# Decoder kernel: a second pass six quarters behind, the context chain through TensorE, spread ternary weights, and moments by GpSimd in the stages ahead

## The chip, the cores and the metric

One NeuronCore of one Trainium2 chip. The metric is the device time of one execution in microseconds, median of three. PE is TensorE, DVE VectorE, ACT ScalarE, POOL GpSimd, SP the engine whose queue issues the transfers.

## What is computed

Two decoder layers over 128 sequences of 64 tokens of width 128, with a context of width 96:

```python
x = x + L0_attn(layernorm(x))          # 16 heads, softmax, relative bias, layernorm of the output
x = x + L0_xattn(layernorm(x), ctx)    # attention to the context, projection
x = x + L0_ffn(layernorm(x))           # 128 -> 64, each of the 64 through its own 16 ReLUs, -> 128
x = x + L1_attn(layernorm(x))          # causal, 16 heads, ALiBi, projection
x = x + L1_xattn(layernorm(x), ctx)    # BitNet: ternary weights, int8 activations (see below)
x = x + L1_ffn(layernorm(x))           # 16 experts, top 2, and 2 shared ones, SiLU gate
```

A BitNet product rounds its input to int8 with one scale for the whole tensor, and its weights to -1, 0, 1:

```python
w_scale = max(mean(abs(W)), 1e-5); qW = sign(W) * (abs(W) > 0.5 * w_scale)
i_scale = max(max(abs(x)), 1e-8) / 127; qx = clip(round(x / i_scale), -128, 127)
out = qx @ qW.T * (w_scale * i_scale) + b
```

L1_xattn runs the context through two of them (d2v, img), the text through one (txt), two attention blocks (att0, att1), and then a network 256 -> 512 -> 128 (f1, ReLU, f2).

## The kernel before, in words

The 8192 tokens are 64 tiles of 128 (`x[:, t, :]`), or 16 groups of 512. The kernel is a row of stages. Each is a block in which every engine has its own instruction stream, and engines meet only by semaphores; between blocks stands a barrier of all engines. The stages are: load; `mean_and_rstd` ln1; `attention` for a0 and x0 together (128 steps of a tile); ln3; `shrink_ffn`; ln4; `attention` a1 (64 steps); ln5; `bitnet` (its input scale, the text product, attention, input scale, and `bit_ffn` in two passes); ln6; `experts`.

**`mean_and_rstd`** turns the statistics `st6` that VectorE took of each tile in the stage ahead into `mean`, `rstd` and `nmr` of all 64 tiles: eight operations of VectorE, a square root by ScalarE, and six filler products by TensorE. The stage behind it normalises its first two groups at once (VectorE, in `shrink_ffn` group 1 by ScalarE) and leaves the rest to GpSimd (`normalise`).

**`shrink_ffn`**. A step takes one group through a pipeline by lags: turn (1), shrink (2), expand (4), gather (5), down (7). `gather` of a group waits for `copy_gT` of the group before, the first operation of VectorE's step. `beside(s)` puts other work at the end of VectorE's step: sums of absolute weights, the largest absolute context, at step 12 (W_AT) the scales of the weights through a transposition by TensorE, from step 14 the ternary weights (`ternary`, a comparison and a second operation), two a step in the order d2v, img, txt, att0, att1, f1, f2, and at step 19 (C_AT) the scale of the context. In steps 12, 13, 19 and 20 TensorE waits with `down` until VectorE has read the transposed column (`across_read`).

**`attention` a1**. A step: TensorE scores tile t into banks 0 to 3 (`score`), VectorE subtracts the row maxima (`shift`), TensorE transposes them (`turn_p`), ScalarE takes exponentials, TensorE mixes (`mix`), VectorE divides (`finish`), TensorE turns and projects, VectorE adds to x (`update_x`) and takes statistics. `score` of the next tile waits for the subtraction. Beside it runs the context chain, one chunk of 512 tokens a step: ScalarE rounds, GpSimd quantises, three steps later TensorE multiplies and ScalarE moves, then VectorE takes the largest absolute value. Round n = 0 (d2v) begins at step 0, n = 1 (img) at 24, n = 2 (quantised image, averages) at 48. Between two rounds, at step 20 or 44, VectorE reduces to one column (`amax`), GpSimd reduces that over the partitions (`partition_all_reduce`), and three steps later VectorE makes the scales (`ctx_scale`).

**`bit_ffn`, second pass**. A group has four quarters c. TensorE makes the hidden quarter (`hidden`, four banks), ScalarE takes the ReLU into `hf`, GpSimd (c = 0) and VectorE (c = 1 to 3) quantise into `hq` (two groups deep), TensorE multiplies back (`down(g, j)`, whose j = 0 waits for all four quantised quarters and for the update two groups earlier), VectorE updates x and takes statistics. TensorE's order is hidden(s, c), down(s - 1, c): four quarters behind.

**`experts`**. At step s the gates of group s are made, and `down` of group s - 1. Routing goes by octets q of two groups: `shift(q)` on VectorE, `exps(q)` on ScalarE, `route(q)` on VectorE (some twenty small operations), `turn_comb(q)` on TensorE behind the first quarter of group 2q. At step 1 ScalarE's order is: its SiLUs, `copy_ht` of groups 4 and 5, `exps(1)`. `copy_ht(5)` waits for a turn that TensorE does behind `down(0)`.

## Time and profile before

| | us |
|---|---|
| median of three runs | 1504.85 (1499.22 to 1508.99) |
| profiled execution, its own time | 1503.69 |
| its span on the core | 1501.9 |
| busy PE, DVE, ACT, POOL | 1347.3, 1173.6, 827.1, 572.9 |

The busy times are sums over the whole span; each stage has its own limit, so they have to be read by stage.

### The profile page before, as it was taken

The numbers are of one execution on the slowest core, as the hardware profiler recorded it, in microseconds if no ns is written. First come the engines' busy times: TensorE is split into PE (matmuls) and PEld (weight loads), VectorE is DVE, ScalarE is ACT, GpSimd is POOL, SyncE is SP. The second block draws the span as 40 slices with busy tenths as digits, with TensorE's granted clock in tenths as the row PEclk, the third lists the DMA queues.
The fourth block names the chain that finished last, engine by engine and source line by source line (L and its number), as shares of the span: only waits on it lengthen the run. The fifth ranks groups of instructions, "written<-read, shape, count | busy, mean of one in ns | idle before, by whom it ended". The sixth has DMA issues, their size and how long they took to land. (4 is left out here: it accounts for less than half of the span.)

```text
span 1501.9 us, 44997 instructions
## 1 busy us (share of the span) xinstructions
PE 1347.3 (90%) x18399; PEld 902.0 (60%) x18454; DVE 1173.6 (78%) x2473; ACT 827.1 (55%) x1338; POOL 572.9 (38%) x651
## 2 busy tenths in 40 slices
PE   4999999999999979987999999976885577899998
PEld 1777777677777743333777777753661244566665
DVE  5788888988888878985888888976898775566564
ACT  1566766675555437763775775635873473333331
POOL 1355566633223038703653654520457113221100
PEclk9999999999999979999999999967997898999999
DMA  6112201110110000000100000000000002224433
GB/s 258 21 20 60 64 19 21 20 21 18 20 20 17 16 1 2 1 1 5 20 16 16 17 17 17 16 2 1 3 4 1 0 2 58 59 72 101 115 73 100
DMA packets 25531, 49.27 MB, mean 33 GB/s; under 512 B 7408, under 2 KB 8432, under 8 KB 24688
## 3 DMA queue, kind: packets, MB, share of 16 engines
q1 hardware_dynamic: 25328, 46.40, 12.7%
q8 instruction: 148, 2.42, 0.7%
q14 instruction: 55, 0.45, 0.1%
HBM read 29.59 MB, written 4.72 MB: 23 GB/s over the span
## 5 line engine op out<-in xcount | busy, mean ns | idle before, releaser
L510 DVE TENSOR_REDUCE sb_ring<-banks 128x16 f32<-128x1024 f32 x192 | 234.1, 1219 | 54.5 <-PE banks L256 35.1
L414 ACT ACTIVATE sb_ring<-banks 128x1024 f32<-128x1024 f32 x192 | 196.5, 1024 | 139.9 <-PE banks L280 136.6
L513 DVE TENSOR_TENSOR sb_ring<-banks,sb_ring 128x1024 f32<-128x1024 f32 x192 | 235.1, 1224 | 6.6
L304 PE MATMUL banks<-sb_ring 128*64 128x18 f32 x6144 | 215.2, 213 | 2.6 <-DVE sb_ring L525 2.6
L304 PEld LDWEIGHTS banks<-sb_ring 128*64 128x64 f32 x6144 | 196.8, 139 | 32.9 <-issue 32.7
L280 PE MATMUL banks<-sb_pack_first,sb_ring 128*128 128x128 f32 x1536 | 209.7, 280 | 3.3 <-ACT sb_ring L408 1.8
L280 PEld LDWEIGHTS banks<-sb_pack_first,sb_ring 128*128 128x128 f32 x1536 | 171.5, 142 | 52.0 <-issue 49.2
L672 POOL TENSOR_SCALAR sb_ring<-sb_x,sb_mean,sb_rstd 128x128 f32<-128x128 f32 x120 | 94.8, 794 | 214.8 <-PE banks L216 214.8
L256 PE MATMUL banks<-sb_G,sb_ring 32*64 32x256 f32 x3072 | 133.0, 402 | 6.9 <-DVE sb_ring L513 4.9
L756 POOL TENSOR_SCALAR sb_G<-sb_G 128x512 bf16<-128x512 f32 (+1 forms) x48 | 92.1, 1918 | 70.0 <-ACT sb_G L485 68.3
L1707 ACT ACTIVATE sb_ring<-banks 128x512 f32<-128x512 f32 x80 | 47.8, 597 | 127.5 <-PE banks L1656 127.5
L926 ACT ACTIVATE sb_G<-banks,sb_pack_rest 128x512 f32<-128x512 f32 x128 | 88.7, 779 | 40.4 <-PE banks L851 39.0
L1771 DVE TENSOR_TENSOR sb_G<-banks,sb_ring 128x512 f32<-128x512 f32 x80 | 55.2, 691 | 58.6 <-PE banks L1657 32.4
L256 PEld LDWEIGHTS banks<-sb_G,sb_ring 32*64 32x64 f32 x3072 | 45.2, 130 | 90.4 <-issue 54.9
L1806 POOL TENSOR_SCALAR sb_ring<-sb_x,sb_mean,sb_rstd 128x128 f32<-128x128 f32 x56 | 45.1, 818 | 123.4 <-PE banks L1633 123.4
L1656 PE MATMUL banks<-sb_G,sb_pack_rest 128*128 128x512 f32 x160 | 84.8, 612 | 0.8 <-DVE sb_G L1771 0.8
L1071 POOL TENSOR_SCALAR sb_ring<-sb_x,sb_mean,sb_rstd 128x128 f32<-128x128 f32 x56 | 55.3, 998 | 76.6 <-PE banks L834 76.6
L1657 PE MATMUL banks<-sb_G,sb_pack_rest 128*128 128x512 f32 x160 | 83.0, 601 | 0.0
L408 ACT ACTIVATE sb_ring<-banks 64x512 f32<-64x512 f32 x96 | 60.8, 633 | 31.3 <-PE banks L240 29.4
L1664 PE MATMUL banks<-sb_pack_rest,sb_G 128*128 128x128 f32 x640 | 74.2, 274 | 2.6 <-DVE sb_G L1764 2.6
L533 DVE TENSOR_TENSOR sb_x<-banks,sb_x 128x128 f32<-128x128 f32 x128 | 37.2, 291 | 49.6 <-ACT sb_ring L419 39.1
L1664 PEld LDWEIGHTS banks<-sb_pack_rest,sb_G 128*128 128x128 f32 x640 | 73.0, 192 | 4.7 <-DVE sb_G L1764 2.8
(284 smaller groups left out, 2641.8 us busy)
## 6 DMA issues: line engine op xcount, KB each, us to landing
sb_G<-scratch_comb SPq DMA_DIRECT2D x64, 256.0 KB, 5.5
sb_G<-sb_ring SPq DMA_DIRECT2D x736, 16.0 KB
sb_x<-in_x SPq DMA_DIRECT2D x8, 512.0 KB, 7.4
out_x<-sb_x SPq DMA_DIRECT2D x8, 512.0 KB
sb_G<-in_ctxT SPq DMA_DIRECT2D x4, 768.0 KB, 5.5
sb_G<-in_pack_early SPq DMA_DIRECT2D x1, 2688.0 KB, 15.9
sb_pack_rest<-in_pack_rest SPq DMA_DIRECT2D x1, 2399.5 KB, 21.1
scratch_comb<-sb_ring SPq DMA_DIRECT2D x8, 64.0 KB, 1.5
```

Of the source, the lines that this page charges most:

```text
L256: mm = pe.matmul(ps[r][64 * b:64 * b + 64, 0:256], lhsT=qT[h, g % 2, n:n + 64], rhs=km[h, g % 2, :, n:n + 64], start=True, stop=not causal)
L280: mm = pe.transpose(ps[4 + c // 4][:, P * (c % 4):P * (c % 4) + P], sx[:, t % 2, P * c:P * c + P], sb["ident"][:])
L304: mm = pe.matmul(OB[h, 2 * VW * c:2 * VW * c + 2 * VW], lhsT=pt[:, t % 2, P * c + 64 * b:P * c + 64 * b + 64], rhs=vb[:, g % 2, j, b, c, : ...
L414: act.activation(pt[:, t % 2, :].rearrange("p (g n) -> p g n", g=2), sb["banks"][:, 4:6, :], ACT.Exp).then_inc(s_exp, 1)
L510: dve.tensor_reduce(out=nmx[:, t % 2, :].rearrange("p (g h) -> p g h", g=4), in_=scores, axis=AX.X, op=ALU.max).then_inc(s_max, 1)
L513: dve.tensor_tensor(heads(sx[:, t % 2, :]), scores, nmx[:, t % 2, :].rearrange("p (g h) -> p g h", g=4) .unsqueeze(3).to_broadcast([P, 4, ...
L672: ins = pool.tensor_scalar(xn[:, t % 4, :], x[:, u, :], mean[:, u:u + 1], rstd[:, u:u + 1], ALU.subtract, ALU.mult)
L756: pool.tensor_scalar(out, rnd[0:rows, i % 2, :], ROUND, 127.0, ALU.subtract, ALU.min).then_inc(s_cq, 1)
L926: act.activation(hid[:, g % 2, c, :], EB[c % 4][:, :], ACT.Relu, bias=sb["b_1"][:, c:c + 1], scale=sb["w_1"][:, c:c + 1]).then_inc(s_hid, 1)
L1656: pe.matmul(ps[a][:, :], lhsT=sb["w_gate"][:, c, :], rhs=hT[:, tokens(g)], start=True, stop=True).then_inc(s_gate, 1)
L1657: pe.matmul(ps[a + 1][:, :], lhsT=sb["w_up"][:, c, :], rhs=hT[:, tokens(g)], start=True, stop=True).then_inc(s_up, 1)
L1664: mm = pe.matmul(DB[g % 2][:, P * j:P * j + P], lhsT=hid[:, g % 2, c, P * j:P * j + P], rhs=sb["w_down"][:, c, :], start=(c == 0), stop=(c ...
```

## The change

1. `batch_moments`: mean and rstd of 8 tiles by GpSimd, with a power of -0.5 for the root. It runs in the x0 half of the first attention, in `shrink_ffn` and in the second pass of `bit_ffn`, each time for batches 0 to 6; batch 7 is done in the stage that uses it, after its group 5 (7 in `shrink_ffn`). `mean_and_rstd` goes for ln3, ln4 and ln6 with its fillers; `shrink_ffn` gets six fillers of its own. ln1 and ln5 stay.
2. The context chain begins 4 steps later (BEGIN), and the reduction over the partitions goes by two transpositions in `score` at steps 25 and 26 (49 and 50), with VectorE's part ahead of its `shift`.
3. One ternary weight a step, steps 14 to 20.
4. Second pass: `down` stands six quarters behind `hidden`; VectorE's order in a step is update, stats (both of group s - 3), quantise; before it was stats (s - 3), update (s - 2), quantise.
5. `exps(1)` in `experts` stands ahead of the copies.

```diff
+def batch_moments(sb, sem, pool, tag):
...
+    def moments(b):
+        r = slice(8 * b, 8 * b + 8)
+        count[0] += 1
+        pool.tensor_tensor(mean[:, r], st6[:, r, 1], st6[:, r, 4], ALU.add)
+        pool.tensor_tensor(dif[:, r], st6[:, r, 1], st6[:, r, 4], ALU.subtract)
+        pool.tensor_tensor(var[:, r], st6[:, r, 2], st6[:, r, 5], ALU.add).then_inc(s_sum, 1)
+        pool.wait_ge(s_sum, count[0])
+        pool.tensor_scalar(mean[:, r], mean[:, r], 0.5, None, ALU.mult)
+        pool.tensor_tensor(dif[:, r], dif[:, r], dif[:, r], ALU.mult)
+        pool.tensor_scalar(var[:, r], var[:, r], 1.0 / DIM, LN_EPS, ALU.mult, ALU.add).then_inc(s_half, 1)
+        pool.wait_ge(s_half, count[0])
+        pool.tensor_scalar(dif[:, r], dif[:, r], 0.25, None, ALU.mult).then_inc(s_quarter, 1)
+        pool.wait_ge(s_quarter, count[0])
+        pool.tensor_tensor(var[:, r], var[:, r], dif[:, r], ALU.add).then_inc(s_var, 1)
+        pool.wait_ge(s_var, count[0])
+        pool.tensor_tensor(rstd[:, r], var[:, r], sb["minus_half"][:], ALU.pow).then_inc(s_root, 1)
+        pool.wait_ge(s_root, count[0])
...
+                n = scaled(t, 1)
+                if n is not None:
+                    pe.wait_ge(s_cm, (NG + 1) * (n + 1))
+                    mm = pe.transpose(ROW, sb["amax"][:], sb["ident"][:])
+                n = scaled(t, 2)
+                if n is not None:
+                    pe.wait_ge(s_cspread, n + 1)
+                    mm = pe.transpose(COL, sb["amax_row"][0:1, :], sb["ident"][0:1, 0:1])
                 mm.then_inc(s_sc, 1)
...
                 dve.wait_ge(s_sc, t + 1)
+                n = scaled(t, 1)
+                if n is not None:
+                    dve.tensor_reduce(out=sb["amaxall"][0:1, :], in_=ROW, axis=AX.X, op=ALU.max).then_inc(s_cone, 1)
+                    dve.wait_ge(s_cone, n + 1)
+                    dve.tensor_copy(sb["amax_row"][0:1, :], sb["amaxall"][0:1, 0:1].to_broadcast([1, P])).then_inc(s_cspread, 1)
+                n = scaled(t, 2)
+                if n is not None:
+                    dve.tensor_scalar(sb["isc"][:], COL, 1e-8, 1.0 / 127.0, ALU.max, ALU.mult).then_inc(s_cs, 1)
...
+                b = batch(s - NP, 13)
+                if b is not None and b < NT // 8 - 1:
+                    pool.wait_ge(s_xt, 8 * b + 8)
+                    pool.wait_ge(s_norm, NPQ + 2 * b + 2)
+                    moments(b)
-                    pool.partition_all_reduce(sb["amaxall"][:], sb["amax"][:], P, bass.bass_isa.ReduceOp.max).then_inc(s_call, 1)
...
-                if W_AT + 2 <= s < W_AT + 6:
-                    for i in range(2 * (s - W_AT - 2), min(2 * (s - W_AT - 1), len(names))):
-                        ternary(i, names[i])
+                if W_AT + 2 <= s < W_AT + 2 + len(names):
+                    ternary(s - W_AT - 2, names[s - W_AT - 2])
...
+                if g == 7:
+                    moments(NT // 8 - 1)
+                if g in (11, 13, 15):
+                    pool.wait_ge(s_st, g - 9)
+                    moments((g - 11) // 2)
+            for b in range(3, NT // 8 - 1):
+                pool.wait_ge(s_st, 2 * b + 2)
+                moments(b)
...
-                new, old = at(s, 0), at(s, 1)
                 for c in range(NC):
-                    if new is not None:
-                        hidden(new, c)
-                    if old is not None:
-                        down(old, c)
+                    new, old = NC * s + c, NC * s + c - BEHIND
+                    if new < NC * NG:
+                        hidden(new // NC, new % NC)
+                    if 0 <= old < NC * NG:
+                        down(old // NC, old % NC)
...
-                for lag, do in ((3, stats), (2, update), (0, quantise)):
+                for lag, do in ((3, update), (3, stats), (0, quantise)):
...
+                if g >= 5 and g % 2:
+                    pool.wait_ge(s_st, g - 3)
+                    moments((g - 5) // 2)
+            pool.wait_ge(s_st, NG - 2)
+            moments(NT // 8 - 2)
...
+                if s == 1:
+                    exps(1)
                 for n in range(NG):
                     if turned_at(n) == s:
                         copy_ht(n)
                 for q in range(NQ):
-                    if shifted_at(q) == s:
+                    if shifted_at(q) == s and s != 1:
                         exps(q)
```

## Rows read from the trace of the kernel before

**Rows 1.** Windows by stage: from:to, length; busy PE, PEld, DVE, ACT, POOL; clock; DMA.
```profile
543.50:546.60 3.10, 2.72 (x6) 0.72 (x6) 2.07 (x9) 1.55 (x3) 0.00 (x0) 0.50 0.00 0
546.60:689.50 142.90, 127.26 (x868) 49.65 (x869) 121.13 (x255) 90.38 (x132) 75.74 (x72) 0.95 0.00 1
...
1180.00:1245.70 65.70, 49.78 (x441) 29.81 (x448) 46.44 (x128) 46.72 (x64) 11.07 (x16) 0.97 0.00 1
```

**Rows 2.** Timeline at the first removed seam: start, length, engine, line, operation.
```profile
543.59 0.27 DVE L86 TENSOR_TENSOR sb_mean<-sb_st 128x64 f32<-128x64 f32 x1 [1.22 <-PEq L1856]
...
546.61 1.12 DVE L941 TENSOR_SCALAR sb_ring<-sb_x,sb_mean,sb_rstd 128x128 f32<-128x128 f32 x4 [0.53 <-PEq L77]
...
547.78 1.11 PE L834 MATMUL banks<-sb_pack_first,sb_ring 128*128 128x128 f32 x4 [1.47 <-DVE sb_ring L941]
```

**Rows 3.** Timeline of PE at the start of a1 and of the experts.
```profile
694.25 0.60 PE L216 MATMUL banks<-sb_pack_first,sb_ring 128*128 128x128 f32 x4
...
1249.94 0.66 PE L1633 MATMUL banks<-sb_pack_first,sb_ring 128*128 128x128 f32 x4 [1.47 <-DVE sb_ring L1780]
1251.29 1.08 PE L1642 MATMUL banks<-sb_pack_rest,sb_G 128*128 128x16 f32 x8 [0.69 <-ACT sb_G L1692]
1252.21 1.10 PE L1633 MATMUL banks<-sb_pack_first,sb_ring 128*128 128x128 f32 x4
1253.99 1.89 PE L1642 MATMUL banks<-sb_pack_rest,sb_G 128*128 128x16 f32 x8 [0.69 <-ACT sb_G L1692]
```

**Rows 4.** Groups of POOL by line: busy us, mean ns, idle before.
```profile
L689 POOL TENSOR_TENSOR sb_var<-sb_var,sb_dif 128x8 f32<-128x8 f32 x8 | 1.6, 201 | 0.7
```

**Rows 5.** Shrink stage: PE timeline, and VectorE's L1008 by minimum, median, maximum ns.
```profile
637.19 1.16 PE L869 MATMUL banks<-sb_pack_rest,sb_ring 128*128 128x128 f32 x8
...
658.89 1.06 PE L860 MATMUL banks<-sb_G,sb_pack_rest 128*32 128x512 f32 x8 [2.13 <-DVE sb_ring L971]
...
663.34 1.16 PE L869 MATMUL banks<-sb_pack_rest,sb_ring 128*128 128x128 f32 x8
...
L1008 DVE TENSOR_SCALAR sb_G<-sb_G,sb_wnthr x7: 273/473/1106, 637.4 to 663.8; 128x128 f32<-128x128 f32 x4, 96x128 f32<-96x128 f32 x1, 128x1024 f32<-128x1024 f32 x1, 128x512 f32<-128x512 f32 x1
```

**Rows 6.** a1: ACT, POOL and DVE timelines, and L1120 by minimum, median, maximum ns.
```profile
708.65 0.80 ACT L485 ACTIVATE sb_G<-sb_G,sb_roundc,sb_inv 96x512 f32<-96x512 f32 x1
...
800.36 0.38 POOL L760 PARTITION_ALL_REDUCE sb_amaxall<-sb_amax  x1 [5.59 <-DVE sb_amax L634]
...
805.18 1.23 DVE L510 TENSOR_REDUCE sb_ring<-banks 128x16 f32<-128x1024 f32 x1 [0.90 <-PE banks L260]
...
L1120 DVE TENSOR_REDUCE sb_amaxall<-banks x3: 279/279/279, 1016.2 to 1176.9; 1x1 f32<-1x128 f32 x3
```

**Rows 7.** Timeline of DVE at the end of a1.
```profile
1008.17 0.68 DVE L541 TENSOR_REDUCE sb_avg<-sb_G 128x8 f32<-128x512 f32 x1
```

**Rows 8.** Timeline of the second pass: PE, ACT, DVE.
```profile
1229.88 0.22 PE L1519 MATMUL banks<-sb_ring 128*128 128x128 bf16 x1 [0.73 <-issue]
...
1230.59 0.22 PE L1519 MATMUL banks<-sb_ring 128*128 128x128 bf16 x1
...
1230.79 2.91 ACT L1546 ACTIVATE sb_ring<-banks,sb_pack_rest,sb_osc_img 128x512 f32<-128x512 f32 x4 [0.82 <-PE banks L1510]
...
1231.67 0.49 DVE L1556 TENSOR_SCALAR sb_ring<-sb_ring,sb_inv 128x512 bf16<-128x512 f32 x1 [0.47 <-ACT sb_ring L1546]
...
1233.42 0.86 DVE L1567 BATCH_NORM_STATS2 sb_st<-sb_x 128x6 f32<-128x128 f32 x4
...
1234.21 0.73 DVE L1561 SCALAR_TENSOR_TENSOR sb_x<-banks,sb_osc,sb_x 128x512 f32<-128x512 f32 x1
...
1234.52 2.91 ACT L1546 ACTIVATE sb_ring<-banks,sb_pack_rest,sb_osc_img 128x512 f32<-128x512 f32 x4 [0.82 <-PE banks L1510]
```

**Rows 9.** Timeline of the experts' second step: DVE and PE.
```profile
1288.96 0.28 DVE L1741 TENSOR_REDUCE sb_ring<-sb_ring 128x8 f32<-128x128 f32 x1 [7.15 <-ACT sb_ring L1696]
...
1296.83 1.02 PE L1656 MATMUL banks<-sb_G,sb_pack_rest 128*128 128x512 f32 x2
```

More of the change, by code:

```diff
@@ L105, in _ @@
             act.activation(rstd[:], var[:], ACT.Sqrt).then_inc(s_rooted, 1)
+def batch_moments(sb, sem, pool, tag):
+    s_sum, s_half, s_quarter, s_var, s_root = (sem(tag + n) for n in (
+        "_b_sums", "_b_halves", "_b_quarter", "_b_variance", "_b_rooted"))
+    st6, mean, rstd, dif, var = (sb[n] for n in ("st6", "mean", "rstd", "dif", "var"))
+    count = [0]
+    def moments(b):
[15 more added lines that the diff above has]
+        pool.wait_ge(s_root, count[0])
+    return moments
 def attention(nc, sb, ps, sem, layers, loaded=None, d=None):
@@ L128, in attention @@
         "stats", "mean", "rooted", "inverted", "moments", "normed", "scaled", "added"))
-    s_ctx, s_eps, s_yd, s_xs = S("ctx_loaded"), S("o_eps"), S("y_divided"), S("x_stats")
+    s_ctx, s_eps, s_yd, s_xs, s_xt, s_nmr = (S(n) for n in (
+        "ctx_loaded", "o_eps", "y_divided", "x_stats", "x_late_stats", "minus_mean"))
     s_lm, s_lh, s_lq, s_lv, s_lr, s_ln = (S("ln_" + n) for n in ("sums", "halves", "quarter", "variance", "rooted", "inverted"))
@@ L148, in attention @@
     bias_out = sb["bo_" + late]
-    FIRST, LAST, CHAIN, BIAS_AT = -1, 12 if causal else 6, NG + 8, 20
+    FIRST, LAST, BEGIN, CHAIN, BIAS_AT = -1, 12 if causal else 6, 4, NG + 8, 20
     full = sb["ident"][:].bitcast(BF16)
@@ L164, in chunk, with scaled @@
         return None, None
-    def scaled(s):
-        return s // CHAIN if causal and s >= 0 and s % CHAIN == NG + 4 and s // CHAIN < 2 else None
+    def scaled(s, lag):
+        n, r = divmod(s - lag - BEGIN, CHAIN)
+        return n if causal and r == NG + 4 and 0 <= n < 2 else None
     def tile(s, lag):
@@ L740, in add_bias @@
                 pool.tensor_tensor(v, v, bias_out[:].unsqueeze(1).to_broadcast([P, 4, DIM]), ALU.add).then_inc(s_pre, 1)
+            moments = batch_moments(sb, sem, pool, late)
             if causal:
@@ L756, in quantise_ctx @@
                     pool.tensor_scalar(out, rnd[0:rows, i % 2, :], ROUND, 127.0, ALU.subtract, ALU.min).then_inc(s_cq, 1)
-                n = scaled(s)
-                if n is not None:
-                    pool.wait_ge(s_cm, (NG + 1) * (n + 1))
-                    pool.partition_all_reduce(sb["amaxall"][:], sb["amax"][:], P, bass.bass_isa.ReduceOp.max).then_inc(s_call, 1)
             for g in range(NG):
@@ L765, in _ @@
                 add_bias(g)
+                if g == 5:
+                    moments(NT // 8 - 1)
                 for s in range(4 * g - 10, 4 * g - 6):
                     quantise_ctx(s)
-            for s in range(4 * NG - 10, NT):
+            for s in range(4 * NG - 10, NT + BEGIN + 4):
                 quantise_ctx(s)
@@ L909, in program @@
                     down(out)
+            full = sb["ident"][:].bitcast(BF16)
+            for _ in range(6):
+                pe.matmul(SB.rearrange("p (a b) -> p a b", a=2), lhsT=full[:, 0:P],
+                          rhs=full.unsqueeze(1).to_broadcast([P, 2, 2 * P]), start=True, stop=True)
             steps(program)
@@ L978, in update @@
                 for j in range(4):
[L979 removed]
+                    ins = dve.bn_stats(sb["st6"][:, 4 * g + j, :], x[:, 4 * g + j, :])
+                ins.then_inc(s_st, 1)
             def weight_sum(n):
@@ L1083, in add_bias @@
                 pool.tensor_tensor(v, v, sb["b_out"][:].unsqueeze(1).to_broadcast([P, 4, DIM]), ALU.add).then_inc(s_base, 1)
+            moments = batch_moments(sb, sem, pool, "ffn")
             for g in range(2, NG + 2):
@@ L1088, in _ @@
                 add_bias(g - 2)
+                if g == 7:
+                    moments(NT // 8 - 1)
+                if g in (11, 13, 15):
[4 more added lines that the diff above has]
+                moments(b)
 def input_scale(nc, sb, ps, sem, tag):
@@ L1494, in bit_ffn @@
     HB, OB = ps[0:4], ps[4:6]
-    LAST = 3
+    LAST, BEHIND = 4, 6
     def steps(program):
@@ L1583, in _ @@
         def _(pool):
+            moments = batch_moments(sb, sem, pool, "f2")
             for g in range(NG):
@@ L1801, in _ @@
         def _(pool):
+            moments = batch_moments(sb, sem, pool, "experts")
             for g in range(2, NG):
@@ L1808, in _ @@
                 ins.then_inc(s_norm, 1)
+                if g == 5:
+                    moments(NT // 8 - 1)
         @block.sync
@@ L1908, in decoder_kernel @@
         sbuf("mv_o", [P, 16, 2])
-        for name, width in (("rstd_o", 16), ("nmr_o", 16), ("eps_o", 1)):
+        for name, width in (("rstd_o", 16), ("nmr_o", 16), ("eps_o", 1), ("minus_half", 8)):
             sbuf(name, [P, width])
```

30 lines of the change are left out of this document (16 added, 14 removed).

## The prediction, made before the change was run

> **What bounds the kernel now.** I read the busy time of each stage first, then the timeline at the seams that the change touches, then the waits inside the stages. The kernel is a row of stages with a barrier between them, so a microsecond saved in one stage is saved at the end, unless it comes back inside that stage. The rows of the stages [rows 1] show three kinds. The normalisation between two stages takes 3.1 us in which nothing of either stage runs. The shrink stage has TensorE busy 127 of 143 us, so it is bound by TensorE where nothing interrupts it. The second pass of the two-layer network has PE, DVE and ACT at 50, 46 and 47 of 66 us: no engine is full, which is a sign of a loop of waits.
>
> **Three normalisations leave the seams.** At the seam before the shrink stage VectorE starts the moments at 543.59 and the first normalised tile at 546.61 [rows 2], so 3.02 us lie on the path, and the same at the two other seams. What comes back is TensorE. (a) Before the shrink stage six filler products now stand ahead of the first transposition; they take 2.72 us at the low clock the busy PE of the first row of [rows 1], so the transposition starts at 543.59 + 2.72 = 546.3 in place of 547.78 [rows 2]: 1.5 us. TensorE is then busy without a gap, and if its clock rises a little sooner some of the 1.1 us transpositions take 0.6 (as in [rows 3]); ends 1.4 and 3.0, taken 1.8. (b) The causal attention keeps its own four fillers, one small product and three fillers: at the low clock about 7 x 0.45 + 0.4 = 3.5 us (0.45 is 2.72 / 6), so its first transposition starts near 692.9 in place of 694.25 [rows 3]: 1.4 (1.0 to 3.0). (c) The experts have no fillers and now start with a cold TensorE. Before, the first transposition (0.66) and the first logits (1.08) ran at the high clock and the second ones (1.10 and 1.89) at the low one [rows 3]; with all at the low one the chain is (1.10 - 0.66) + (1.89 - 1.08) = 1.25 longer, which leaves 3.0 - 1.25 = 1.8 (0.5 to 3.0). Together 5.0.
>
> The moments now cost GpSimd eleven small operations a batch. Eight of them stand in the trace as the batch of the a0 half, of 0.20 to 0.25 us, the last as [rows 4], 1.9 us in all with their waits. The power is in no row. Its bounds are 0.2 us (that row) and some 2 us, ten times it; I take 0.4 and 2.4 us for a batch. In the x0 half and in the shrink stage GpSimd has four tiles and a bias a quad and rests otherwise; behind "moments" there stand the next `normalise` and `add_bias`, whose reader, the next turn, comes in the step after. In the f2 pass there stands the next quantised quarter (below). The last batches (6) start when the statistics of group 13 are there and have two updates of VectorE as cover. So they cost nothing if the power is under 2.5 us.
>
> **Ternary weights one a step.** In the steady shrink stage a step is 7.66 us, all TensorE. From the `down` at 637.19 to that at 663.34 [rows 5] three steps took 26.15 us; TensorE's own work there is 7.66 + 7.66 + 7.0 (no transposition in the last) = 22.3. The rest is waits on `copy_gT`, the first operation of VectorE's step, that stood behind two ternaries a step (one is the 2.13 us wait on L971 [rows 5]). With one a step VectorE needs 6.4 + 0.6 us a step. The first, d2v, stays slow, for it lies beside GpSimd's bias addition: a comparison that takes 0.27 us alone takes up to 1.11 there [rows 5]; it still ends at 639.6, and copy_gT is due at 640.3. So 3.8 us go. The ternaries of f1 and f2 now fall in steps 19 and 20, ahead of the context's scale: f1's 2.0 us fit in the wait of VectorE for TensorE's row of maxima, f2's 1.2 us stand in front of the scale for which TensorE holds `down`, and give back 0.6. Net 3.2 (1.5 to 4).
>
> By the Trainium skill (SBUF — State Buffer, section "SBUF: two separate sides") VectorE and GpSimd take their common port by an exclusive lock for a whole instruction, and the loser waits. The 1.11 beside 0.27 agrees. It speaks against more GpSimd work beside VectorE; what that would give is the second rival.
>
> **The context chain.** The all-reduce at step 20 ran beside everything [rows 6]: VectorE read its result three steps later and did not wait. So taking it away gives 0. In its place, at steps 25 and 26 and again 24 steps later, there are: a transposition of a column, then a reduction of one row (0.28, as the one in [rows 6]), a copy of a little less and two handovers of 0.05, in front of the `shift`, on the loop score, shift, score; and in the next step a second transposition and a scalar operation from PSUM of 0.16. That is about 0.25 + 0.6 and 0.2 + 0.1, less what the loop has in hand (VectorE waits up to 0.90 for the scores in these steps [rows 6]): 1.0 a chain, 2.0 for two (ends 0 and 3). Every chunk comes four steps later. At the start the 0.80 us of L485 [rows 6] no longer stand between the exponentials and the query copy for which TensorE waited: -0.7 (0 to -1.5). At the end four averages that VectorE did within the steps now come after step 67, when it has nothing else: 4 x 0.6 (the 0.68 of [rows 7], overlapping) = +2.5 (1.5 to 3); GpSimd's last quantised chunk ends before them. That the steps lose four averages gives under 0.5, which I leave out. Together +3.8.
>
> By the Trainium skill (GPSIMD Engine Reference, section "4.1 Engine selection") a reduction along the partitions belongs on GpSimd; by it too this part gives nothing, and the sum is the same.
>
> **The second pass.** Now a group takes 1234.52 - 1230.79 = 3.73 us [rows 8], of which ACT works 2.91 and waits 0.82. The loop: last ReLU of a group, its quantisation (0.49), `down` of the first quarter, only then the next hidden quarter, next ReLU. With six quarters between them three hidden quarters go ahead of that `down`. What binds next? ACT: 2.91. TensorE: 0.71 a quarter (1230.59 - 1229.88) = 2.84. VectorE: 3 x 0.49 + 0.73 + 0.86 = 3.06, about 2.95 as neighbours overlap. And a new loop: `down(g, 0)` waits for the update of group g - 2, which now stands behind the quantisation of g: quantisation 0.57 with its handover, update 0.73, 0.05, then 0.91 from the start of `down` to a ReLU (1229.88 to 1230.79), ReLU 0.73 = 2.99. I take 3.05, with some contention. Fifteen groups: 15 x 0.68 = 10.3 saved. The tail behind the last quantisation is three updates and three statistics where it was two and three: +0.9. Net 9.4 (5 to 11). GpSimd's quarter of group g + 1 may come 2.2 us late before the ReLU of g + 2 wants it; a batch of 2.4 us begins about 1.5 us ahead of that quarter's input, so it is covered.
>
> **The exponentials of the second octet.** VectorE waits 7.15 us at 1288.96 for the exponential [rows 9], which stood on ACT behind the copies of groups 4 and 5, and the second copy waits for a turn behind the whole `down(0)`. TensorE in turn waits 3.15 us for the routing weights and then runs one pair of products at the low clock, until the third quarter starts at 1296.83 [rows 9]. With the exponential at 1281.8 the routing (4.4 us) is done at 1286.5, before TensorE asks at 1290.1; two quarters of 1.72 from 1290.35 put that start at 1292.1: 4.8 us (3 to 5.5).
>
> **Sum.** -5.0 - 3.2 + 3.8 - 9.4 - 4.8 = -18.6 us on the profiled execution, which took 1503.7 us (span 1501.9 and 1.8 around it): 1485.1. The median of the three runs is 1.2 higher; I forecast 1486. A measurement of this kernel can tell about 1% from no change, that is 15 us: faster begins at 1489.8.
>
> **Rivals.** (1) *The power is slow, and the kernel is slower.* Place: GpSimd in the f2 pass. From a power of 2.5 us the next quarter comes late, and every further microsecond costs one for each of 7 batches there, and about 3 in the shrink stage (three batches in the loop, less slack, and the end). At 6 us that is 3.5 x 10 = 35: 1485 + 35 = 1520. Against it: simple operations of the same size take 0.20 [rows 4]. 4%. (2) *The lock eats the f2 gain.* 7 batches of ten operations of 0.2 us hold VectorE in full: 14 us, and 1486 + 14 = 1500. For: VectorE is nearly full at 2.95 of 3.05, and the row beside GpSimd's bias [rows 5]. Against: GpSimd's operations are short, and a batch comes every second group. 8%; half of it, 1493, 10%. (3) *The loop binds elsewhere*: at 3.3 us a group the pass gives 15 x 0.43 - 0.9 = 5.6, so 1490: 12%. (4) *The seams and the chain come out at their good ends*: cold starts no longer, chain hidden: 6 us better, 1480: 12%; the good ends of f2 with it, 1477. (5) *The f2 reorder does nothing* (the wait was the statistics): 1495, 4%. The forecast itself (1482 to 1489.5) has 50%.
>
> From these: faster by over 1% 0.68 (forecast, the good ends, and the near half of 3), slower 0.04, within 1% 0.28. The range takes in 1477 to 1495 and leaves the full lock and the slow power out.
>
> **What would show it.** Groups of four ReLUs every 3.0 to 3.1 us in place of 3.73, with ACT's wait near 0.1. No wait of VectorE over 1 us for the exponential in the experts' second step. Steps of 7.7 us for the three slow ones in the shrink stage. The first transposition 2.7 us after the barrier there, 1.2 after it in the experts. In the causal attention two steps longer by a microsecond and a stage end 2.5 us later after its last scores. It would be wrong if the power takes microseconds, if VectorE's quantisations grow beyond 0.5 us, or if the granted clock falls in a stage where it now is 1.

## The result: 12.2 us faster, 0.8%, of a forecast of 1.2%

| | before | after |
|---|---|---|
| median of 10 runs each, us | 1502.76 (1498.47 to 1508.99) | 1490.60 (1482.49 to 1499.90) |
| ratio | 1 | 0.9923, 95% interval 0.9895 to 0.9951 |
| profiled execution, us (span) | 1503.69 (1501.9) | 1493.02 (1491.2) |

The forecast was 1486 with a range of 1477 to 1495. The median is 4.6 us above it; the gain is under the 1% that I had set as the bound of "faster". The profiled executions stand 10.7 us apart, where 18.6 had been summed up. In what follows "high clock" and "low clock" are a granted clock of 1.00 and 0.50 (2.4 and 1.2 GHz), and a stage starts cold when its first products run at the low one.

The stages of the changed kernel, as those of [rows 1] (columns: stretch, its length, busy time of PE, weight loads, DVE, ACT and POOL with the number of instructions, granted clock, DMA share, GB/s). From the top: shrink stage, causal attention, normalisation and text, second pass with its tail, experts.

```profile
543.10:683.40 140.30, 128.75 (x874) 49.66 (x874) 122.90 (x255) 90.26 (x132) 104.30 (x144) 0.96 0.00 1
683.40:1010.90 327.50, 302.70 (x4708) 222.73 (x4725) 266.02 (x492) 191.24 (x290) 161.18 (x130) 0.95 0.08 14
1010.90:1043.90 33.00, 20.02 (x86) 10.38 (x87) 26.05 (x100) 23.43 (x34) 0.00 (x0) 0.81 0.00 1
...
1180.00:1239.90 59.90, 49.34 (x441) 29.85 (x448) 47.98 (x129) 45.06 (x64) 36.72 (x79) 0.96 0.00 1
1239.90:1491.00 251.10, 239.13 (x1160) 157.96 (x1160) 142.29 (x312) 81.14 (x127) 49.08 (x65) 0.97 0.35 87
```

GpSimd has 37 us of work in the second pass where it had 11. To see where time is won and lost I lay one mark of the one trace against the same mark of the other. The last column adds up to the 10.7 us.

| between these marks | before | after | difference | forecast |
|---|---|---|---|---|
| start to the first normalised tile or moment at the shrink stage | 543.59 | 543.11 | -0.5 | 0 |
| to the first steady `down` of the shrink stage | 38.57 | 35.96 | -2.6 | -1.8 |
| to its last `down` | 103.08 | 100.66 | -2.4 | -3.2 |
| to the first row maximum of the causal attention | 15.47 | 14.12 | -1.35 | -1.4 |
| row maxima 0 to 13 | 62.75 | 61.92 | -0.8 | -0.7 |
| 13 to 14 | 4.44 | 5.75 | +1.3 | 0 |
| 14 to 59 (both chains) | 205.69 | 207.53 | +1.85 | +2.0 |
| 59 to 63 | 19.34 | 20.52 | +1.2 | 0 |
| to the start of the BitNet attention (with the tail) | 51.87 | 54.34 | +2.5 | +2.5 |
| to the first ReLU of the second pass | 136.27 | 137.35 | +1.1 | 0 |
| to the first normalised tile of the experts | 67.70 | 58.67 | -9.0 | -9.4 - 3.0 |
| to the third quarter of the experts' group 2 | 48.06 | 44.61 | -3.45 | +1.25 - 4.8 |
| to the last update | 200.77 | 202.37 | +1.6 | 0 |

**The power.** The groups of GpSimd in the moments (busy us, mean ns of one, idle before), against the 201 ns of [rows 4]: the power of 128x8 elements takes 1.69 us, six to eight times its neighbours. Below them stands a batch in the second pass with the quarter ahead of it and the one behind it, from GpSimd's timeline:

```profile
L132 POOL TENSOR_TENSOR sb_rstd<-sb_var,sb_minus_half 128x8 f32<-128x8 f32 x24 | 40.5, 1688 | 1.9
L120 POOL TENSOR_TENSOR sb_mean<-sb_st 128x8 f32<-128x8 f32 x24 | 6.4, 267 | 55.1 <-DVE sb_st L608 32.7 <-DVE sb_st L1041 22.3
...
1203.69 0.69 POOL L1660 TENSOR_SCALAR sb_ring<-sb_ring,sb_inv 128x512 bf16<-128x512 f32 x1 [1.04 <-ACT sb_ring L1617]
1204.34 0.21 POOL L120 TENSOR_TENSOR sb_mean<-sb_st 128x8 f32<-128x8 f32 x1
...
1206.78 1.67 POOL L132 TENSOR_TENSOR sb_rstd<-sb_var,sb_minus_half 128x8 f32<-128x8 f32 x1
1208.55 0.98 POOL L1660 TENSOR_SCALAR sb_ring<-sb_ring,sb_inv 128x512 bf16<-128x512 f32 x1
```

From 1204.34 to 1208.45 GpSimd is away, 4.1 us: a batch is nine operations, eight short ones (2.4 us with their waits) and the power. The prediction's "eleven" and the "ten" short ones of the experiments are miscounted; the diff shows nine. ScalarE's timeline shows who waits: every second group's first ReLU, for GpSimd's quarter.

```profile
1202.74 4.80 ACT L1617 ACTIVATE sb_ring<-banks,sb_pack_rest,sb_osc_img 128x512 f32<-128x512 f32 x7 [0.79 <-POOL sb_ring L1660]
1207.76 0.78 ACT L1617 ACTIVATE sb_ring<-banks,sb_pack_rest,sb_osc_img 128x512 f32<-128x512 f32 x1 [0.22 <-PE banks L1581]
1209.63 4.79 ACT L1617 ACTIVATE sb_ring<-banks,sb_pack_rest,sb_osc_img 128x512 f32<-128x512 f32 x7 [1.09 <-POOL sb_ring L1660]
```

The pass starts with 3.0 us a group, as forecast (GpSimd's quarters at 1190.74, 1193.90 and 1196.91), but from the first batch on two groups take 6.6 us (6.9 in the pair shown). In the causal attention the one batch (behind group 5) does the same: GpSimd's quantised chunks come late behind it, so ScalarE's rounding (L529) stands in the way of its copy of the queries, and TensorE waits 1.14 us for that. The timelines of GpSimd, ACT and PE there:

```profile
751.29 1.67 POOL L132 TENSOR_TENSOR sb_rstd<-sb_var,sb_minus_half 128x8 f32<-128x8 f32 x1
...
753.05 5.92 POOL L816 TENSOR_SCALAR sb_G<-sb_G 96x512 bf16<-96x512 f32 x3
...
755.01 0.81 ACT L529 ACTIVATE sb_G<-sb_G,sb_roundc,sb_inv 96x512 f32<-96x512 f32 x1 [1.40 <-POOL sb_G L816]
...
755.73 0.67 ACT L426 ACTIVATE sb_ring<-banks,sb_bqs_a 128x512 f32<-128x512 f32 x1
...
756.45 0.39 PE L315 MATMUL banks<-sb_G,sb_t_d2v 96*128 96x512 bf16 x1 [1.14 <-ACT sb_ring L426]
```

**The parts that came out as forecast.** In the experts VectorE's wait of 7.15 us [rows 9] is 0.38 (DVE's timeline):

```profile
1274.82 0.29 DVE L1821 TENSOR_REDUCE sb_ring<-sb_ring 128x8 f32<-128x128 f32 x1 [0.38 <-ACT sb_ring L1774]
```

TensorE goes from 1280.91 without a gap through the third quarter at 1284.54. Its cold start is there too: the first products run at the low clock, as the second ones of [rows 3]. PE's timeline:

```profile
1241.10 1.11 PE L1711 MATMUL banks<-sb_pack_first,sb_ring 128*128 128x128 f32 x4 [6.31 <-DVE sb_ring L1860]
1242.91 1.89 PE L1720 MATMUL banks<-sb_pack_rest,sb_G 128*128 128x16 f32 x8 [0.69 <-ACT sb_G L1770]
...
1280.91 1.10 PE L1734 MATMUL banks<-sb_G,sb_pack_rest 128*128 128x512 f32 x2
...
1284.54 1.02 PE L1734 MATMUL banks<-sb_G,sb_pack_rest 128*128 128x512 f32 x2
...
1480.54 6.33 PE L1742 MATMUL banks<-sb_pack_rest,sb_G 128*128 128x128 f32 x40 [2.58 <-DVE sb_G L1844]
```

The last line is the end of the kernel: the last `down` takes 6.33 us, most of it at the low clock (0.50 from 1480.50 to 1483.50), where the same product took 4.73 before, behind the same wait:

```profile
1492.83 4.73 PE L1664 MATMUL banks<-sb_pack_rest,sb_G 128*128 128x128 f32 x40 [2.59 <-DVE sb_G L1764]
```

That is the +1.6 of the last row of the table. The change edits nothing at this place, nor in the BitNet stages (+1.1), nor in the four steps 59 to 63 (+1.2): 3.9 us of clock. But the traces of the experiments below show that only the last of the three is the luck of an execution. The last `down` takes 6.2 to 6.4 us in all ten traces that have the early exponential and no fillers in the experts, and 4.73 in the three that have the exponential at its old place (before, experiments 1 and 9) and in experiment 11, which has fillers there. The BitNet stages take 137.1 to 137.4 us in the six traces with the power behind group 5 of the causal attention, and 135.8 to 136.7 in the eight others. So these 2.7 us come back with parts of the change, through the clock; how they do so is not shown.

### The profile page after: what moved, and what is told of

It reads as the page before. It is cut to its first block and busy times, and to the rows that moved or that the text cites. A ratio compares the mean times of both kernels' runs of the same rounds, so it can differ in the third digit from the quotient of the medians.

```text
span 1491.2 us, 45142 instructions
## 1 busy us (share of the span) xinstructions
PE 1347.4 (90%) x18391; PEld 905.1 (61%) x18446; DVE 1171.1 (79%) x2450; ACT 819.8 (55%) x1331; POOL 657.1 (44%) x868
## 3 DMA queue, kind: packets, MB, share of 16 engines
q8 instruction: 148, 2.42, 0.7%
## 5 line engine op out<-in xcount | busy, mean ns | idle before, releaser
L722 POOL TENSOR_SCALAR sb_ring<-sb_x,sb_mean,sb_rstd 128x128 f32<-128x128 f32 x120 | 95.1, 795 | 189.6 <-PE banks L252 189.1
L1785 ACT ACTIVATE sb_ring<-banks 128x512 f32<-128x512 f32 x80 | 47.8, 597 | 127.1 <-PE banks L1734 125.8
L988 ACT ACTIVATE sb_G<-banks,sb_pack_rest 128x512 f32<-128x512 f32 x128 | 88.6, 779 | 38.0 <-PE banks L909 36.6
L1887 POOL TENSOR_SCALAR sb_ring<-sb_x,sb_mean,sb_rstd 128x128 f32<-128x128 f32 x56 | 44.8, 812 | 106.2 <-PE banks L1711 106.2
L713 POOL TENSOR_SCALAR sb_ring<-sb_x,sb_mean,sb_rstd 128x128 f32<-128x128 f32 x56 | 43.8, 794 | 76.0 <-PE banks L252 76.0
```

Of the source, the lines that this page charges most:

```text
L722: ins = pool.tensor_scalar(xn[:, t % 4, :], x[:, u, :], mean[:, u:u + 1], rstd[:, u:u + 1], ALU.subtract, ALU.mult)
L988: act.activation(hid[:, g % 2, c, :], EB[c % 4][:, :], ACT.Relu, bias=sb["b_1"][:, c:c + 1], scale=sb["w_1"][:, c:c + 1]).then_inc(s_hid, 1)
```

## The experiments

Times are ratios to runs of the kernel before on the same chip. Its own median moves (1504.29, 1508.24 and 1502.83 in the three groups), so ratios are compared. Most of what follows rests on the interval between marks, which is repeated to 0.1 us where the clock is whole.

**1. The new order of the second pass alone**, in the kernel before.

```
-                new, old = at(s, 0), at(s, 1)
...
+                    new, old = NC * s + c, NC * s + c - BEHIND
...
-                for lag, do in ((3, stats), (2, update), (0, quantise)):
+                for lag, do in ((3, update), (3, stats), (0, quantise)):
```

> The kernel before with the new order of the second pass alone, and nothing else of the change. Theory (the reorder is worth what was forecast, the power is what spoils it): groups of four ReLUs every 3.01 us from end to end, in place of 3.73, since no batch of moments stands on GpSimd; the pass is 15 x 0.72 = 10.8 us shorter, its tail about 1.4 longer (three updates and three statistics), so 9.4 less on the whole and a median of about 1493.5. Rival (the loop itself binds at 3.3 us a group, whatever GpSimd does): 3.3 us a group, 5 us less, 1497.5.

1491.12 us, ratio 0.9899 (0.9858 to 0.9940). The 64 ReLUs take 48.45 us from first start to last end, before 59.4: 3.0 a group, as the theory has it. First ReLU to the experts' first tile is 57.6 in place of 67.7, so 10.1 us for this part (forecast 9.4). This part alone measures no slower than the whole change.

**2. A product for the power.**

```
-        pool.tensor_tensor(rstd[:, r], var[:, r], sb["minus_half"][:], ALU.pow).then_inc(s_root, 1)
+        pool.tensor_tensor(rstd[:, r], var[:, r], sb["minus_half"][:], ALU.mult).then_inc(s_root, 1)
```

> The changed kernel with the power in every batch of moments replaced by a product of the same size; it leaves out the inverse root, so its output is another. The number of GpSimd operations stays. Theory (the 1.69 us of the power is the cost): a batch takes 2.4 us, the group of four ReLUs 3.01 us in all of the second pass; 3.3 us off the pass, 1.5 off its tail, 1.3 off the causal attention (GpSimd's chunk no longer late at step 14): 6 us less than the changed kernel, 1484.5. Rival (the small operations hold the port that VectorE shares): the ten others are still there, groups stay at 3.2 to 3.3 us, at most 1.5 us less.

1487.30 us, 0.9871 (0.9837 to 0.9905): 0.5% less than the changed kernel's 0.9923, with intervals that overlap. The output is another, as the root is left out. The marks are clear. The ReLUs take 47.8 us (after: 50.9), the stretch to the experts' first tile 53.9 (58.7), row maximum 13 to 14 takes 4.44 (5.75), and one step of the shrink stage that took 7.98 is back at 7.66: 4.8 + 1.3 + 0.3 = 6.4 us are the power's. The port rival falls as a price of VectorE's: all eight short operations are there, and VectorE holds its 3.0 us a group. The execution did not keep all of it: the experts began colder (37 us to their first `down`, after 33.5).

**3. Two powers a batch in the second pass.**

```
+        if times == 2:
+            pool.tensor_tensor(dif[:, r], var[:, r], sb["minus_half"][:], ALU.pow)
```

> The changed kernel with two powers in place of one in each batch of the second pass (the first into a tile that nothing reads). Theory: the batch stands ahead of GpSimd's quarter of the next group, for which ScalarE waits, so each microsecond more costs one: 5 batches x 1.7 = 8.4, and 2 x 1.7 = 3.3 at the end of the pass, where two batches stand one behind the other: 11.7 us more than the changed kernel, pairs of groups at 8.3 us in place of 6.6. Rival (port): a power is one more operation among eleven; under 2 us more.

1501.52 us (10 runs), 0.9977 (0.9948 to 1.0006): 0.54% or 8 us above the changed kernel's ratio. First ReLU to the experts' first tile takes 69.6 us in place of 58.7, 10.9 of the theory's 11.7. ScalarE's timeline has the pair of groups at 1211.94 - 1203.72 = 8.22 us, so 1.62 more for a power of 1.67, and its wait has grown from 0.80 (1.09 in the pair shown above) to 2.42:

```profile
1203.72 4.79 ACT L1619 ACTIVATE sb_ring<-banks,sb_pack_rest,sb_osc_img 128x512 f32<-128x512 f32 x7 [2.42 <-POOL sb_ring L1662]
1208.74 0.78 ACT L1619 ACTIVATE sb_ring<-banks,sb_pack_rest,sb_osc_img 128x512 f32<-128x512 f32 x1 [0.23 <-PE banks L1583]
1211.94 4.79 ACT L1619 ACTIVATE sb_ring<-banks,sb_pack_rest,sb_osc_img 128x512 f32<-128x512 f32 x7 [2.42 <-POOL sb_ring L1662]
```

**4. The batch split over two groups**, the same work.

```
+                    moments((g - 5) // 2, 0)
+                if g >= 6 and g % 2 == 0:
+                    moments((g - 6) // 2, 1)
```

> The changed kernel, with the batch of the second pass in two parts: the ten short operations behind GpSimd's quarter of an odd group, the power behind that of the next even group. The same work on GpSimd. Theory (what counts is how long GpSimd is away at a stretch: 3.9 us against the 2.3 us of slack): neither part is over 2.3 us, so groups every 3.01 us and 3.0 to 3.3 us less than the changed kernel, 1487.5; the tail stays. Rival (port, or GpSimd's total work): nothing changes, 6.6 us for two groups, 1490.6.

1480.35 us, 0.9820 (0.9778 to 0.9862). The ReLUs now run in one piece (29 of them in the window of this line), with no wait for GpSimd, which has the same work as before:

```profile
1200.06 21.88 ACT L1626 ACTIVATE sb_ring<-banks,sb_pack_rest,sb_osc_img 128x512 f32<-128x512 f32 x29
```

The ReLUs take 47.75 us, 3.2 less than in the changed kernel. The medians stand 10 us apart; the split accounts for 3.2 of it. In this profile the clock also stood better elsewhere (row maxima 59 to 63 took 17.4 us, after 20.5), so the rest is not shown to be the split's. So it isn't how much GpSimd does but how long it is away at a stretch.

**5. All batches where GpSimd has time.**

```
             if causal:
+                moments(NT // 8 - 1)
...
-                if g == 5:
-                    moments(NT // 8 - 1)
```

> The changed kernel with all moments kept and moved to where GpSimd has time: in the second pass the batch in two parts as in the run with the split batch, its last batch of the pass moved into the experts (behind group 3), and the causal attention's one batch to the head of GpSimd's program there, ahead of the first memset, in place of behind group 5. Theory (only a batch that makes somebody wait costs): 3.2 us off the loop of the pass, about 1.5 off its tail, 1.3 off step 14 of the causal attention: 6 us less than the changed kernel, 1484.5, and the interval from the 63rd score to the end as before. Rival (port or total work of GpSimd): as the changed kernel in the attention; no gain over the split batch alone.

1488.13 us beside 1508.24 of before, 0.9869 (0.9835 to 0.9903). In the causal attention the batch is done at 686 and the memset behind it still starts when its own wait ends:

```profile
684.35 1.67 POOL L135 TENSOR_TENSOR sb_rstd<-sb_var,sb_minus_half 128x8 f32<-128x8 f32 x1
689.94 1.81 POOL L814 MEMSET sb_G<- 128x2048 f32 x1 [3.93 <-DVE sb_G L707]
```

Row maximum 13 to 14 is back at 4.44 us; first ReLU to the experts' first tile is 54.0, 1.5 under the split batch alone (tail), 4.7 under the changed kernel. All three places are shown. But the experts gave 3 to 5 us back: 36.6 us to their first `down` and 18.4 to the second, where the changed kernel has 33.5 and 16.7, because TensorE ran at 1.2 GHz in 20 of their first 37 us (by the granted clock there; the changed kernel's products are at the high clock 12 us after the first tile). That is taken up in experiment 11.

**6. The same with the all-reduce**, and the chunks four steps earlier.

```
-    FIRST, LAST, BEGIN, CHAIN, BIAS_AT = -1, 12 if causal else 6, 4, NG + 8, 20
+    FIRST, LAST, BEGIN, CHAIN, BIAS_AT = -1, 12 if causal else 6, 0, NG + 8, 20
...
+                    pool.partition_all_reduce(sb["amaxall"][:], sb["amax"][:], P, bass.bass_isa.ReduceOp.max).then_inc(s_call, 1)
```

> The same with the context chain put back to GpSimd's all-reduce and its chunks four steps earlier, as in the kernel before. Theory (the chain costs what the two traces show): two chains 0.4 and 1.4 us and a tail of 2.5 come off, the start of the causal attention is 1.9 us longer again: 2.4 us less than the run with the moved moments. Rival (the chain is hidden, or the start's gain is the greater): within 0.5 us of it, or more.

1482.92 us, 0.9839 (0.9811 to 0.9867), 5.2 us under experiment 5 on the same chip; the profiled spans are equal (1481.5 and 1480.9), as this one's steps 59 to 63 took 2.1 us more, among other places where the clock differs. Of the marks, row maxima 20 to 59 take 177.4 us (179.3 with the chain of transpositions), so the two chains cost 1.85. Row maxima 0 to 13 take 62.8 (62.2, and 60.9 in experiment 2): the earlier chunks cost 0.5 to 1.9 here. From row maximum 63 to the BitNet attention the traces with the chain have 51.1 to 54.6 us, the four without it 49.1 to 51.9. In the mean that is 52.8 against 50.7. On balance (an estimate: 1.85 + 2.1, less 0.5 to 1.9) the chain with its later chunks loses 2 to 3.5 us; this pair of traces alone gives less, for its tails differ by 0.4 the other way.

**7. The normalisations back in the seams.**

```
         next_phase()
+        mean_and_rstd(nc, sb, ps, sem, "ln3", LN_EPS)
         shrink_ffn(nc, sb, ps, sem)
```

> The changed kernel with its three normalisations put back into the seams, as in the kernel before, and no moments on GpSimd in the stages. Theory (by the traces the seams gave 2.6, 1.3 and 1.8 us and the power took back 3.3 in the pass, 1.5 at its end and 1.3 in the attention): 0.4 us quicker to equal, 1490.3, so that this part of the change was worth nothing as it was built. By my forecast's sum it would be 5.0 us slower, 1495.6.

1492.49 beside 1508.24, 0.9903 (0.9873 to 0.9932), against the changed kernel's 0.9923: this part was worth nothing that can be measured as it was built; my 5.0 us would have made it 0.9956, outside the interval. First ReLU to the experts' first tile is 57.0 us with the 3 us seam in it, 1.6 less than the 58.7 of the changed kernel, which has the power in place of the seam; the last `down` to the first row maximum is 15.3 (after 14.1).

**8. Ternary weights two a step.**

```
-                if W_AT + 2 <= s < W_AT + 2 + len(names):
-                    ternary(s - W_AT - 2, names[s - W_AT - 2])
+                if W_AT + 2 <= s < W_AT + 6:
```

> The changed kernel with two ternary weights a step in the shrink stage again. Theory (a ternary queued ahead of VectorE's copy holds up TensorE's next shrink product): by the traces 2.3 us more than the changed kernel (2.9 in the three slow steps, less 0.5 ahead of the scale), and the waits on the copy of 1.9 to 2.1 us are back; by the forecast's sum 3.2. Rival (the steps were slow for another reason, such as the bias addition of GpSimd beside them): the down products stand where they stand in the changed kernel.

1489.57, 0.9876 (0.9836 to 0.9915); the time doesn't resolve 2.3 us. The trace does: first to last `down` takes 103.17 us in place of 100.66, and the waits on VectorE's copy are back ([rows 5] has the same one):

```profile
646.23 1.06 PE L918 MATMUL banks<-sb_G,sb_pack_rest 128*32 128x512 f32 x8 [1.25 <-DVE sb_ring L1033]
655.37 1.06 PE L918 MATMUL banks<-sb_G,sb_pack_rest 128*32 128x512 f32 x8 [2.14 <-DVE sb_ring L1033]
```

**9. The exponential at its old place.**

```
-                if s == 1:
-                    exps(1)
```

> The changed kernel with the exponentials of the second octet at their old place on ScalarE, behind the copies of groups 4 and 5. Theory (they hold up VectorE's routing, and TensorE with it, and let the clock fall): the 7 us wait of VectorE is back, and the third quarter of group 2 starts 4.9 us later than in the changed kernel; 4.9 us slower. Rival (the gap is filled by something else once the start of the experts is colder, or the routing wasn't what TensorE waited for): under 2 us.

1491.86 beside 1502.83, 0.9921 (0.9892 to 0.9950): the same as the changed kernel, so by the time this part is not shown. By the trace it is: the wait is back, and first to second `down` takes 21.8 us in place of 16.7. But the last `down` is back at 4.73 us, and from the second `down` to the last update it takes 195.2 us in place of 196.8. So by the two traces 5.1 us are won at the start of the experts and 1.6 of them lost at their end: 3.5.

```profile
1279.08 0.28 DVE L1819 TENSOR_REDUCE sb_ring<-sb_ring 128x8 f32<-128x128 f32 x1 [7.15 <-ACT sb_ring L1774]
```

**10. Fillers in the last steps of the causal attention**, on the kernel of experiment 5.

```
+                if causal and 58 <= s < 66:
+                    pe.wait_ge(s_v, NG)
+                    for _ in range(2):
+                        pe.matmul(FB.rearrange("p (a b) -> p a b", a=2), lhsT=full[:, 0:P],
```

> The kernel with the moved moments, with two filler products a step on TensorE in the causal attention's steps 58 to 65, where it has no turns, keys, queries and values any more. Theory (the clock falls there in some executions because TensorE has less to do, and costs up to 7 us between scores 60 and 63): these three intervals take 13.5 us in every execution, and the median is 2 us or more under that of the moved moments, 1486. Rival (the fall has nothing to do with what TensorE does in these steps; or the fillers stand in the loop): the intervals still vary, or each of the eight steps is 0.2 to 0.4 us longer, and nothing is gained.

1481.55 us, 0.9854 (0.9828 to 0.9881), four runs within 2.3 us. Row maxima 59 to 63 take 17.4 us here and in the next run; in the twelve traces without these fillers they take 17.4 (three times) to 23.8. The fall is seen in the run of experiment 1, in VectorE's row maxima and the windows of the same stretch:

```profile
977.13 1.23 DVE L510 TENSOR_REDUCE sb_ring<-banks 128x16 f32<-128x1024 f32 x1 [0.18 <-PE banks L260]
983.95 1.21 DVE L510 TENSOR_REDUCE sb_ring<-banks 128x16 f32<-128x1024 f32 x1
989.99 1.23 DVE L510 TENSOR_REDUCE sb_ring<-banks 128x16 f32<-128x1024 f32 x1
996.80 1.21 DVE L510 TENSOR_REDUCE sb_ring<-banks 128x16 f32<-128x1024 f32 x1
```

```profile
970.00:980.00 10.00, 8.54 (x120) 6.76 (x120) 9.01 (x16) 4.06 (x7) 3.84 (x2) 0.82 0.02 3
980.00:990.00 10.00, 10.00 (x100) 7.25 (x99) 6.04 (x14) 2.98 (x5) 2.93 (x2) 0.50 0.01 2
```

With a clock of 0.50 TensorE is full and sets the step, 6.8 us. Two clean traces of two speak for the fillers; as three of twelve were clean without them, that alone would be chance one time in 16, so it is likely, not proven. The ratio is only 0.15% under that of experiment 5, inside the intervals: the time doesn't show it.

**11. All of it**: experiment 5 with the all-reduce, the late fillers, and fillers around the experts' start.

```
+            for _ in range(14):
+                pe.matmul(ps[7].rearrange("p (a b) -> p a b", a=2), lhsT=full[:, 0:P],
...
+            fill(3)
...
+                    if s < 1:
+                        fill(2)
```

> The kernel with the moved moments and GpSimd's all-reduce, with the late fillers, 14 filler products behind TensorE's last product of the second pass, three ahead of the experts' first transposition and two behind each transposition of their first steps. Theory (the experts' start at the low clock costs 1.3 us and up to 4.6, since without the seam's fillers TensorE comes in cold and has gaps of 0.7 us while ScalarE copies): the first down product of the experts starts 32 us after their first normalised tile, as in the kernel before, in place of 33.5 to 36.6, and the whole is 4 us under the run with moved moments and all-reduce: 1479 to 1480, a ratio of 0.981. Rival (the clock falls for reasons that fillers don't touch, or they stand in the path): no gain on it, 0.984.

1473.84 us (1471.06 to 1474.08), ratio 0.9797 (0.9770 to 0.9823): 29.0 us under the kernel before, clear of the changed kernel's interval, and its five runs differ by 3 us where the changed kernel's ten differ by 17. The experts' first products now run at the high clock (0.66 and 1.06 against 1.11 and 1.89), and the first `down` starts 31 us after the first tile:

```profile
1221.12 3.19 PE L1610 MATMUL banks<-sb_pack_first 128*128 128x512 bf16 x14
1225.21 0.81 PE L1756 MATMUL banks<-sb_pack_first 128*128 128x512 bf16 x3 [0.90 <-PEq L1957]
1226.38 0.66 PE L1717 MATMUL banks<-sb_pack_first,sb_ring 128*128 128x128 f32 x4 [0.37 <-DVE sb_ring L1878]
...
1227.73 1.06 PE L1726 MATMUL banks<-sb_pack_rest,sb_G 128*128 128x16 f32 x8 [0.26 <-ACT sb_G L1788]
```

**12. The price of a power by size.**

```
+            for op in (ALU.pow, ALU.mult):
+                for w in (1, 8, 32, 64):
+                    pool.wait_ge(s_pr, n)
+                    pool.tensor_tensor(po[:, 0:w], pi[:, 0:w], ph[:, 0:w], op).then_inc(s_pr, 1)
```

> The changed kernel with a row of single operations on GpSimd at the end of its program in the experts, where it has nothing left to do: the power of 128 partitions by 1, 8, 32 and 64 elements, and the product of the same sizes. It tells two forms of the price apart: a fixed one, about 1.6 us whatever the width (then one power over the whole 128x64 would be the cheap way), or one by the element (0.2 us an element and partition: 0.3, 1.7, 6.4 and 12.8 us). I expect the price by the element, with the product at 0.2 to 0.3 us for all sizes. The time of the kernel stays that of the changed kernel.

The lines of the power, one for each size (minimum, median, maximum ns):

```profile
L1900 POOL TENSOR_TENSOR sb_probe_out<-sb_probe_in,sb_probe_half x1: 674/674/674, 1391.8 to 1391.8; 128x1 f32<-128x1 f32 x1
L1900 POOL TENSOR_TENSOR sb_probe_out<-sb_probe_in,sb_probe_half x1: 1644/1644/1644, 1392.6 to 1392.6; 128x8 f32<-128x8 f32 x1
L1900 POOL TENSOR_TENSOR sb_probe_out<-sb_probe_in,sb_probe_half x1: 5427/5427/5427, 1394.3 to 1394.3; 128x32 f32<-128x32 f32 x1
L1900 POOL TENSOR_TENSOR sb_probe_out<-sb_probe_in,sb_probe_half x1: 10932/10932/10932, 1399.8 to 1399.8; 128x64 f32<-128x64 f32 x1
```

(10932 - 1644) / 56 = 0.166 us a column; the product of 8 to 64 columns takes 0.20 to 0.32. The price goes nearly by the element: eight powers of 8 columns take 8 x 1.64 = 13.2 us and one of 64 takes 10.9, so cutting the work in pieces costs 0.3 us a piece, and one power over all 64 tiles would keep GpSimd away for 11 us.

## Why the prediction was right in direction and 4.6 us too good

The median lies inside the range and just above the 1482 to 1489.5 that had 50%; "faster by over 1%", which had 0.68, did not come.

- **Moments cost nothing: wrong, and this is the step that failed.** I took 0.4 us for the power; it takes 1.69, inside my bounds of 0.2 to 2. But I also set the point from which it costs at a power of 2.5 us, and it costs at 1.69. Experiment 3 gives the slope (1.62 per 1.67 us) and the changed kernel the excess (6.60 less twice the 3.0 of experiment 4, 0.6 a batch), so a batch may last 4.1 - 0.6 = 3.5 us, a power of some 1.1. My own figures, 1.5 us of head start and 2.2 of slack, gave 3.7; I didn't carry them to the threshold. The eight short operations were too small a term as well: 2.4 us in the pass with their waits, where I had 2.0 for all but the power. At the end of the pass I gave the last batch two updates of VectorE as cover; there two batches stand one behind the other, the last ends at 1238.83 where VectorE is done at 1237.39, and holds the barrier (1.6 us by experiment 2). And I did not name the causal attention, where the quantised chunks stand behind the batch (1.3 us). With 3.2 in the loop of the pass and 0.3 in the shrink stage that is 6.4 us (experiment 2), so that the first rival's mechanism was at work at a fifth of its price. The 1.1 us of the BitNet stages, which go with this power, come on top.
- **The seams**: -2.6 (before the shrink stage), -1.35 (a1) against -1.8 and -1.4. These are single draws of the clock: from the start of the shrink stage to its first steady `down` the three traces with the seam take 37.7 to 38.6 us and the eleven without it 35.5 to 36.8. For the experts the cold start was forecast at 1.25 and is 1.5, but it has no fixed size: 33.2 to 36.6 us to the first `down` in the ten traces without the seam or fillers, 31.8 to 33.2 in the three with the seam. With the power's 6.4 back they were worth nothing (experiment 7).
- **Ternary weights**: -2.4 against -3.2. A term too large: the last of the three steps took 7.66, where I had 7.0 for it, and 7.98 stands beside a batch of moments.
- **The context chain**: start -0.8, chains +1.85, tail +2.5 against -0.7, +2.0, +2.5. The start and the tail vary with the clock (the start is -1.9 in experiment 2), so it is in part luck that they came out so near.
- **The second pass**: 3.0 us a group as forecast, 10.1 us by itself (experiment 1) against 9.4. ScalarE bound it, with 0.76 a ReLU and no wait between the 64. My third rival names 3.3 us a group and 1490, and both came out in the changed kernel, but not by its cause: the loop alone runs at 3.0, and the batch makes the 3.3. The port rival was refused by experiment 2. By the Trainium skill (SBUF — State Buffer, section "SBUF: two separate sides") the pair of ports that VectorE and GpSimd share goes to one of them for a whole instruction, for VectorE's operations in a 2-port mode or with two inputs from SBUF. The trace agrees in single cases (one quantisation of 0.49 us takes 0.95 at 1228.65, beside GpSimd's quarter); at 3.0 us a group it did not bind VectorE. What does grow is GpSimd's side: the eight short operations of a batch take 2.36 us beside VectorE's quantisations and 1.89 at the end of the pass (from 1235.19), where there are none. That is 0.5 of the 0.6 us by which a batch is too long; that the ports are the reason is argued, not shown.
- **The exponential**: -4.9 against -4.8 at its own place, by the trace, but +1.6 at the end of the kernel goes with it (experiment 9), so -3.3; a time of its own was not resolved.
- **Not in my sum: the clock**, +3.9 us in this execution in places that the change leaves alone, and a spread of 17 us over ten runs. Of it 1.6 and 1.1 us are in every trace that has the early exponential without fillers, or the power in the causal attention: so they are likely costs of the change, which no row of the kernel before could show. The other 1.2 varies from one execution to the next, and belonged in the bounds.

Predicted -18.6, measured -10.7: +6.4 for the power, +3.9 for the clock, -2.4 for all others. The last term is the sum of the seams, the ternary weights and the rest, which err both ways, so that its size says little.

Left open: which of the fillers of experiment 11 gives how much, what makes the clock fall in one execution of a kernel and not in the next, and how a moved exponential or a power takes clock from a stage hundreds of microseconds later.

## What to carry to other kernels

Ask of work that is moved to a "free" engine not how much it is but how long it keeps the engine away at a stretch, and compare that with the slack of whatever is queued behind it at each of the places where it will stand, the last one before a barrier too. An operation that no row prices deserves a run by itself before it goes into a loop. When a seam goes, its fillers go too: look at what the next stage's first products will cost at the low clock.

## What I had not expected of the hardware

GpSimd's power is 8 to 34 times its product for the same tile (1.64 against 0.20 us at 128x8, 10.9 against 0.32 at 128x64) and goes nearly by the element. And a gap of 4.7 us in TensorE's work went with some 13 us at 1.2 GHz in experiment 5, from the gap's end on, and two gaps of 0.7 us in the next 35 us were followed by falls of 7 and 3 us; in the changed kernel, after a gap of 6.3 us and a fall as long, the same gaps of 0.7 had no fall behind them. With fillers in the gaps (experiment 11, one trace) the granted clock stayed at 1.00 from the second pass to the last update, across a gap of 2.6 us too.
